# Expert stage on eight cores: another order of TensorE's last four groups, and the last first-weight transfers further ahead

### Which function is being tuned?

```python
x [64, 3, 96, 96] -> tokens [64, 36, 192]            # 288 tokens a core
xn = l2norm(x); logits = xn @ (scale * l2norm(phi))  # 64 experts, one slot each
d = softmax(logits over tokens); c = softmax(logits over experts)
xs = einsum("bmd,bmn->bnd", xn, d)
h  = gelu(einsum("bnd,ndh->bnh", xs, w1) + b1)       # w1 [64, 192, 768]
ys = einsum("bnh,nhd->bnd", h, w2) + b2              # w2 [64, 768, 192]
y  = einsum("bnd,bmn->bmd", ys, c)
out = layernorm(x + y)
```

### What does the change do?

The loop ends one group earlier, and the last three groups are written out in another order: `up(14)` stands ahead of `down(12)`, and `up(15)` ahead of `down(13)` only. The counts of the holds change with it. First weights of pairs 25 to 31 are issued behind the second weights of pairs 19 to 23, not of pairs 20 to 26; pair 24 stays behind pair 19. VectorE's copies follow the order.

```diff
-HOLD_FIRST, HOLD_SECOND, HOLD_LAST = {4: 20, 3: 20}, {4: 20, 3: 20}, (20, 6, 4)
+HOLD_FIRST, HOLD_SECOND, HOLD_LAST = {4: 20}, {4: 20}, (10, 20, 6)
+FIRST_BEHIND = {19: (24, 25), 20: (26,), 21: (27, 28), 22: (29,), 23: (30, 31), **{pair: () for pair in range(24, PAIRS)}}
...
                     load_w2(sp, mem, w, pair, loaded)
-                    if pair + ahead < PAIRS:
-                        first_weights(pair + ahead)
+                    for other in FIRST_BEHIND.get(pair, (pair + ahead,)):
+                        first_weights(other)
...
-                for g in range(FOURS - 2):
+                for g in range(FOURS - 3):
...
+                up(FOURS - 3)
+                share(FOURS - 3)
+                turn(FOURS - 3)
                 up(FOURS - 2)
+                hold_clock(nc, mem, 3, HOLD_LAST[0])
+                down(FOURS - 4)
+                join(FOURS - 4)
+                turn(FOURS - 2)
                 share(FOURS - 2)
-                turn(FOURS - 2)
+                hold_clock(nc, mem, 3, HOLD_LAST[1])
                 up(FOURS - 1)
-                hold_clock(nc, mem, 3, HOLD_LAST[0])
-                turn(FOURS - 1)
                 down(FOURS - 3)
                 join(FOURS - 3)
-                hold_clock(nc, mem, 3, HOLD_LAST[1])
+                turn(FOURS - 1)
                 share(FOURS - 1)
                 hold_clock(nc, mem, 3, HOLD_LAST[2])
                 down(FOURS - 2)
...
                 for g in range(FOURS):
-                    if g < FOURS - 1:
+                    if g < FOURS - 2:
                         copy_up(g)
                     add_bias(g)
-                    if g == FOURS - 2:
-                        copy_up(FOURS - 1)
+                    if FOURS - 3 <= g < FOURS - 1:
+                        copy_up(g + 1)
                     keep_share(g)
```

### What does the profiler show before the change?

The page is one execution under the profiler, slowest core; times in us unless marked ns, Lnnn a source line. Parts: engine busy times, 40 slices in busy tenths (PEclk is TensorE's granted clock), DMA queues, the critical chain, the costliest instruction groups (busy, mean ns, idle before and its releaser), DMA issues. The chain is left out here.

```text
span 365.2 us, 6102 instructions; the slowest of 8 cores (355.0 to 365.2 us)
## 1 busy us (share of the span) xinstructions
PE 300.4 (82%) x2449; PEld 174.9 (48%) x2449; DVE 203.1 (56%) x320; ACT 121.9 (33%) x265; POOL 84.3 (23%) x70
## 2 busy tenths in 40 slices
PE   0899997955887878788789999999999949859993
PEld 0774476732433533344477354454444425636562
DVE  4989966789999999999956211221121111010113
ACT  1101153589998866866214300000100000000012
POOL 1000013014689986666621000000000000000000
PEclk9999998795999989999999899999999978998998
DMA  7999700999998070320209799999999999999950
GB/s 187 278 339 234 146 3 0 308 311 332 355 335 301 0 260 2 129 65 0 66 0 320 268 299 318 349 338 346 349 338 344 347 341 346 307 326 348 341 217 24
DMA packets 12324, 86.89 MB, mean 238 GB/s; under 512 B 1612, under 2 KB 2364, under 8 KB 3912
## 3 DMA queue, kind: packets, MB, share of 16 engines
q1 hardware_dynamic: 12140, 86.39, 72.8%
q10 hardware_dynamic: 156, 0.11, 0.1%
HBM read 86.27 MB, written 0.22 MB: 237 GB/s over the span
## 5 line engine op out<-in xcount | busy, mean ns | idle before, releaser
L945 POOL TENSOR_TENSOR flow<-flow,c_row 128x864 f32<-128x864 f32 x29 | 58.5, 2017 | 28.6 <-DVE flow L1072 27.2
L1072 DVE TENSOR_TENSOR_SCAN flow<-decay,psum 128x864 f32<-128x864 f32 x32 | 62.5, 1952 | 1.1
L646 PE MATMUL psum<-flow,ident 128*128 128x432 f32 x116 | 52.2, 575 | 7.5 <-POOL flow L945 7.1
L1516 ACT ACTIVATE mix_flat<-psum 128x192 f32<-128x192 f32 x16 | 5.3, 330 | 139.9 <-PE psum L1456 139.9
L1560 DVE TENSOR_TENSOR mix_flat<-psum,owner 128x288 f32<-128x288 f32 x16 | 7.3, 456 | 77.8 <-PE psum L1464 77.8
L855 ACT ACTIVATE decay<-first_late,a_neg 128x280 f32<-128x280 f32 x96 | 43.6, 521 | 10.7 <-DVE flow L1072 7.3
L646 PEld LDWEIGHTS psum<-flow,ident 128*128 128x128 f32 x116 | 21.4, 202 | 24.9 <-issue 13.1
L1161 PE MATMUL psum<-early_slots,xs_flat 128*16 128x384 f32 x252 | 32.6, 505 | 0.0
L1542 DVE COPY rows<-psum 128x384 f32<-128x384 f32 x16 | 8.9, 557 | 41.3 <-PE psum L1161 36.9
L1456 PE MATMUL psum<-early_slots,rows 128*32 128x192 f32 x504 | 27.2, 341 | 5.2 <-DMA early_slots<-in_experts 5.2
L1464 PE MATMUL psum<-mix_flat 128*72 128x192 f32 x128 | 24.9, 338 | 7.2 <-ACT mix_flat L1516 7.2
(11 more groups left out here) (227 smaller groups left out, 420.5 us busy)
## 6 DMA issues: line engine op xcount, KB each, us to landing
early_slots<-in_experts SPq DMA_DIRECT2D x42, 1152.0 KB, 29.4
late_slots<-in_experts SPq DMA_DIRECT2D x11, 1152.0 KB, 24.8
middle_slot<-in_experts SPq DMA_DIRECT2D x6, 1152.0 KB, 28.9
early_slots<-in_x_rest SPq DMA_DIRECT2D x3, 1512.0 KB, 20.7
w_slot<-in_experts SPq DMA_DIRECT2D x2, 1152.0 KB, 36.1
late_slots<-in_experts SPq DMA_DIRECT2D x2, 768.0 KB, 36.7
early_slots<-in_x_rest SPq DMA_DIRECT2D x2, 756.0 KB, 19.3
pack<-in_pack SPq DMA_DIRECT2D x1, 1201.5 KB
```

The lines of the kernel that those rows point to most:

```text
L646: last = nc.tensor.matmul(bank(mem, Y_BANK[d] + a, HALF), mem.ident, half(flow(u), a), start=n == 0, stop=n == NS - 1, skip_group_check=True)
L945: nc.gpsimd.tensor_tensor(chunks(flow(u)), chunks(flow(u)), mem.c_row[u % C_ROWS].unsqueeze(1).broadcast_to([128, CH, T]), ALU.mult).then_ ...
L1072: nc.vector.tensor_tensor_scan(tile[:, order], mem.decay[u % DECAYS][:, order], in_psum()[:, order], 0.0, ALU.mult, ALU.add).then_inc(scan ...
```

### What were the times without the change?

| | |
|---|---|
| time, median of 3 runs | 367.86 us (363.43 to 372.91) |
| the profiled execution's own time | 366.97 us |
| its span, slowest core (all: 355.0 to 365.2) | 365.2 us |
| TensorE busy (PE) | 300.4 us (82%) |
| VectorE, ScalarE busy | 203.1 us, 121.9 us |
| read from HBM | 86.27 MB, 237 GB/s over the span |
| on the chain that ended last | PE 26%, transfers into `early_slots` 11% of the span |

### What happened to the run time?

Run time went up by 0.91%.

The changed kernel takes 368.68 us (median of 22 runs, 365.84 to 371.55), the kernel before 365.85 us in the same comparison (22 runs, 362.32 to 373.57). The ratio is 1.0091, with a 95% interval of 1.0058 to 1.0124: about 3.3 us slower (0.0091 x 365.85). The ratio compares only executions in the faster of the chip's two states, so it is not the quotient of the two medians. The profiled execution took 368.45 us, with a span of 366.6 us on its slowest core; the spans of the eight cores are 357.8 to 366.6 us.

The account below looks back on a forecast made before the run. It took a full DMA path, last bytes near 352 us, and then TensorE's own work in the tail as bounds. A tail 5.4 us shorter and down(12) about 7 us later gave about +1.5 us: 369 us, likely 364.5 to 373.5 us.

Parts of the forecast that it names:

- the tail of TensorE: From down(12) to down(13), TensorE's own work: 16.8 us become about 11.4 us, 5.4 us less; after down(13) the same cost.
- what comes earlier pushes something back: Transfer queue: down(10)'s transfer moves back one place, down(11)'s and down(12)'s two each; two places cost about 7 us.
- two limits: Start of down(12): later data give near 335.6 us, TensorE's work behind a late down(11) near 336.5 us.
- The size: Whole kernel: -5.4 us in the tail plus 7 us of later start, about +1.5 us.
- the limit of the data: At down(12): its weights arrive two places later, about 7 us, so it starts near 335.6 us.
- the limit of TensorE's work: At down(12): down(11) near 320 us, 14.2 us of work and some 2 us for lower clock give 336.5 us.
- The lower clock behind down(11)'s wait: At down(11), after 5 us of waiting: some 2 us for the lower clock, recovered by down(12).
- The strongest way to slower: From down(11) through up(14): clock stays lower, the 14 us there grow by 7 us or more, ending near 377 us.
- The bound: End of the kernel: the last bytes still land near 352 us, leaving at most some 4 us of gain.

### Why was the prediction right, and where its sizes were off?

**The main cause.** The change makes the kernel about 3.3 us slower (ratio 1.0091) because seven first-weight transfers overtake second weights in a transfer path that is full (its share is 0.98 or more until 350 us, some 16 us before the end), and TensorE needs the second weights first. The loss has two parts: the second weights come later, and TensorE meets them at its lower clock, since the wait for them is longer. With the new issue order alone the kernel took 369.87 us against 364.51 us, ratio 1.0155, 5.6 us more; with TensorE's new order alone 363.1 us, ratio 0.9977. Behind the later transfers the new order gives back about 2.3 us (5.6 less 3.3). In the changed kernel down(11) starts 6.7 us later than before, counted from down(9) (33.3 against 26.7 us, medians over the cores).

**That the tail of TensorE gets 5.4 us shorter between down(12) and down(13), and no longer behind it: right in sum, wrong in the split.** From down(12) to down(13) the median fell by 6.2 us, from 15.9 to 9.7 us, where 16.8 us was to become 11.4 us. The 16.8 us of the slowest core held a down(12) of 3.46 us, 1.3 us over its 2.16 us at full clock, and the sum kept that. From down(12) to down(14) the median went from 21.9 us (15.9 + 6.0) to 16.5 us (9.7 + 6.8), which is the 5.4 us. The claim that the order costs the same behind down(13) missed by 0.8 us: `turn(15)` and 0.29 us of waiting for VectorE's share now stand there, and the first matmuls of down(13) overlap the last of up(15).

**That what comes earlier pushes something back, one place for down(10), two for down(11) and down(12): right.** down(10) came 2.4 us later (15.4 against 13.0), down(11) 6.7 us (33.3 against 26.7), against 3.5 and 7 us forecast. When down(12)'s weights alone were moved back by two places, it started 6.1 us later (47.2 against 41.1). By the Trainium skill, "DMA: Bandwidth & Descriptors", section "Queues, rings and completion order", each DMA engine consumes the descriptors of a ring in order. The trace agrees as far as it can: a place cost 3.35 us (6.7 / 2) at down(11), near the 3.5 us of one 1,152 KB transfer (1.18 MB at about 340 GB/s), and less, 2.4 us, at down(10).

**That two limits meet at down(12), its data and TensorE's own work: half right.** The second is the binding one. In the changed kernel down(12) waits for no data on any core. When only the second weights of pairs 24 and 25 were moved back, down(12) started 2.5 us earlier than in the changed kernel: its data alone would have allowed that.

**The size: too small, and luck in the total.** The sum was -5.4 + 7 = +1.5 us and the ratio gives +3.3 us. That the 369 us forecast lies so close to the measured 368.68 us is luck: it stood on the 367.86 us of three runs, 2 us above the 365.85 us of the comparison, and this made up for the change that was put too small. The term that was too small is the start of down(12), put at 7 us later. Its start went from 41.1 to 49.7 us after down(9) in the medians, so 8.6 us later: some 6.7 us because down(11) starts later, and 1.8 us because down(12) follows it after 16.5 instead of 14.6 us, with `up(14)` and the lower clock in place of the wait. Once down(12) waits for TensorE and not for data, `up(14)` ahead of it is no longer free: against the kernel with the new issue order alone, the changed kernel starts down(12) 1.7 us later (49.7 against 48.0) and ends its last matmul 3.4 us earlier (74.3 against 77.7), not 5.4. The sum used the limit of the data, 335.6 us, although the limit of TensorE's work, 336.5 us, was the later of the two; with that the sum would have been +2.4 us. I also took the slack before down(12) from the slowest core, where TensorE waited 3.94 us; on the other seven it waited 0.34 to 2.89 us. That a core with less slack is pushed further by the same delay is argued, not shown core by core.

The two terms as measured give 8.6 less 5.4, 3.1 us before rounding, close to the measured 3.3 us, but the traces do not bear out the whole of it. To the end of the last matmul the median grew by only 2.2 us (72.1 to 74.3), and from the slowest core of one kernel to that of the other the span grew by 1.4 us (365.2 to 366.6). Each trace is one execution; where the rest of the 3.3 us lies stays open.

**The lower clock behind down(11)'s wait, put at some 2 us: right, and worth about half of the loss.** Behind waits of 5.1 to 6.7 us for its data, down(11) took 3.6 to 4.1 us on all eight cores where 2.16 us is its length at full clock. With the wait filled by 40 more transposes the granted clock in that stretch was 1.00 instead of 0.50, and the ratio was 1.0046 instead of 1.0091: 1.7 us of the 3.3 us are left. The intervals of the two ratios overlap a little, but from down(11) to down(12) the median fell by 2.1 us (16.5 to 14.3), and down(11) took 2.16 us on all eight cores. By the Trainium skill, "TensorE: Matmul & The Clock Gate", section "What's actually happening", throttled is the default state and activity releases it. The trace agrees: transposes that compute nothing are enough to keep the clock.

**The strongest way to slower, a clock that stays low through `up(14)` and ends near 377 us,** did not come: the hold of 20 transposes behind down(11), at 326.39 us, took its 2.35 us again, and the clock reads 1.00 in the stretch from 330 us, where `up(14)` starts.

**The bound.** At best some 4 us could be gained, since the last bytes still land near 352 us. With TensorE's order alone the gain was 0.8 us, and it ended in waits for data: 2.54 us for the first weights of pair 31 on the slowest core (1.02 to 3.15 us over the cores), 0.44 to 1.40 us at down(13) on six cores, and 0.4 to 1.9 us at the last groups.

### What carries over to other kernels?

When the transfer path is full, issuing one transfer earlier only chooses which other transfer is late: count for each consumer how many places its data move back, multiply by the time of one transfer, and give the early place to what is consumed first. Here a place cost 2.4 to 3.35 us where one transfer takes about 3.5 us, so the product is a little high. Take the slack that should absorb the delay from all cores, not from the slowest alone: here the slowest had the most waiting, 3.94 us against 0.34 to 2.89 us. If a wait of several microseconds can't be avoided, fill it to near its end with harmless matmuls, for moving the wait to another group moved the lower clock along with it. With 0.3 to 2.1 us of the wait left unfilled all eight cores kept their clock; with up to 3.0 us left two of eight lost it.

### What did the runs show of the hardware that was not expected?

- Moving a long wait by one group left the time unchanged: with the wait at down(11) the time was 1.0091 of before, with the wait at down(12) 1.0073, the intervals overlapping. A start 2.5 us earlier was paid back as 2.2 us of lower clock.
- Similar waits ended at different clocks. Behind a hold of 55 transposes and a wait of 2.09 us a group of 48 matmuls took 2.16 us on one core, and behind the same hold and 2.49 us of waiting 3.52 us on another. The length of the wait alone doesn't decide it: a third core of that run waited 2.45 us and took 2.16 us, and before down(12) in the kernel before a core that waited 2.89 us took 2.16 us, another that waited 2.27 us took 3.80 us.
- With all eight cores at it, the slowest core received 313 to 357 GB/s in the stretches shown in which its path was full. By the Trainium skill, "HBM Reference", section "Specifications (TRN2)", two cores that stream at once get about 358 GB/s each; these stretches lie 1 to 45 GB/s under it.
